# A Gelu table load moved behind two chunk copies, and the norms' reciprocal roots computed on another engine

**Trace summary.** One profiled execution on the slowest core, in us unless ns is written; L12 is line 12 of the kernel. 1 busy time (PEld: TensorE's weight loads), 2 busy tenths in 40 slices (PEclk: granted clock), 3 DMA queues, 4 the chain that ended last, 5 costly groups with the idle time before them and its releaser, 6 DMA issues.

```text
span 3716.4 us, 81394 instructions
## 1 busy us (share of the span) xinstructions
PE 3427.4 (92%) x28256; PEld 2860.2 (77%) x28256; DVE 2657.0 (71%) x5175; ACT 2139.9 (58%) x6607; POOL 1176.3 (32%) x992
## 2 busy tenths in 40 slices
PE   3888887899999999999999999999999999999997
PEld 2667666688878888877888788888788887878886
DVE  6555556777777777777777777777677778777773
ACT  2555555555656565656565565656565656565653
POOL 6111113332333333333333333323333334433330
PEclk9999999999999999999999999999999999999999
DMA  4000000000010000000000100000000001000001
GB/s 105 4 4 3 6 20 24 30 1 0 0 39 28 9 1 0 23 28 24 1 0 0 40 28 9 1 0 29 22 24 1 0 0 39 28 9 0 0 0 46
DMA packets 45078, 58.26 MB, mean 16 GB/s; under 512 B 15633, under 2 KB 32013, under 8 KB 44697
## 3 DMA queue, kind: packets, MB, share of 16 engines
q1 hardware_dynamic: 43288, 50.78, 4.4%
q0 software_dynamic: 1536, 4.20, 0.4%
HBM read 50.77 MB, written 4.19 MB: 15 GB/s over the span
## 4 chain that ended last, share of the span: by engine, by line
PE 36%; issue 35%; POOL 11%; ACT 10%; DVE 8%; DMA 0%; POOLq 0%; ACTq 0%; DVEq 0%; SPq 0%
PE S L572 5%; POOL qr L1480 5%; ACT Pr L883 4%; POOL qr L1491 4%; PE A L453 3%; PE A L455 3%; PE A L454 3%; PE A L630 3%; PE S L504 2%; PE T L530 2%; DVE qr L1186 2%; PE T L473 2%; PE O L550 1%; DVE nm L1145 1%; DVE t L1190 1%
## 5 line engine op out<-in xcount | busy, mean ns | idle before, releaser
L1480 POOL TENSOR_TENSOR qr<-qr,t 128x512 f32<-128x512 f32 x448 | 576.8, 1287 | 1364.3 <-DVE t L1190 1364.3
L883 ACT ACTIVATE Pr<-S,nm 128x128 f32<-128x128 f32 x1792 | 634.8, 379 | 568.4 <-DVE nm L1145 518.2
L453 PE MATMUL A<-Wh,xsh 128*128 128x512 f32 x1344 | 577.6, 430 | 8.5 <-ACT V L827 5.3
L455 PE MATMUL A<-Wh,xsl 128*128 128x512 f32 x1344 | 533.8, 397 | 0.0
L454 PE MATMUL A<-Wl,xsh 128*128 128x512 f32 x1344 | 533.7, 397 | 0.0
L1491 POOL TENSOR_TENSOR qr<-qr,rn 128x512 f32<-128x512 f32 x384 | 389.4, 1046 | 235.5 <-DVE rn L1095 235.5
L1145 DVE TENSOR_REDUCE nm<-S 128x8 f32<-128x1024 f32 x224 | 273.3, 1220 | 212.0 <-PE S L504 212.0
L572 PE MATMUL S<-OT,Wo 128*128 128x256 f32 x1792 | 414.9, 379 | 3.0 <-DVE OT L1250 2.1
L897 ACT ACTIVATE PT<-T 128x512 f32<-128x512 f32 x480 | 262.1, 595 | 238.7 <-PE T L530 237.6
L1186 DVE TENSOR_TENSOR qr<-raw,tab 128x512 f32<-128x512 f32 x448 | 385.0, 859 | 13.1 <-ACT raw L833 12.6
L883 ACT ACTIVATION_READ_ACCUMULATOR Pr<-S,nm 128x1 f32 x1792 | 390.3, 218 | 0.0
(11 more groups left out here) (144 smaller groups left out, 7880.2 us busy)
## 6 DMA issues: line engine op xcount, KB each, us to landing
Wraw<-in_l_wqkv SPq DMA_DIRECT2D x72, 256.0 KB, 2.8
W1raw<-in_l_w SPq DMA_DIRECT2D x6, 1364.0 KB, 5.9
Wo<-in_l_wo SPq DMA_DIRECT2D x6, 1024.0 KB, 5.5
W<-in_l_w SPq DMA_DIRECT2D x6, 640.0 KB
kept<-hT SPq DMA_DIRECT2D x8, 256.0 KB, 2.5
qr<-kept SPq DMA_DIRECT2D x1, 2048.0 KB, 8.9
tab<-in_tab_l SPq DMA_DIRECT2D x6, 256.0 KB, 3.3
Wraw<-in_wq SPq DMA_DIRECT2D x4, 256.0 KB, 5.9
```

Of the source, the lines that this page charges most:

```text
L453: mm(ps[:, :], xsh[:, k, toks], Wh[:, k, kind, cols], start=(k == 0 and b.q.kind == "L"), stop=False)
L455: last = mm(ps[:, :], xsl[:, k, toks], Wh[:, k, kind, cols], start=False, stop=(k == KD - 1))
L883: last = f(Pr[:, u % 2, e, a, t, :], S[:, e, a * SEQ + t * P:a * SEQ + (t + 1) * P], ACT.Exp, bias=nm[:, u % 2, i:i + 1], accum_out=rs[:, ...
L1480: p.tensor_tensor(chunk(slot), chunk(slot), t2[:, slot % 2, :], ALU.add).then_inc(g_add, 1)
```

**Old kernel.**

| | us | share of the span |
|---|---|---|
| median of the runs | 3717.45 | |
| the profiled execution's own time | 3718.3 | |
| its span | 3716.4 | 100% |
| TensorE matmul (PE) busy | 3427.4 | 92% |
| TensorE weight load (PEld) busy | 2860.2 | 77% |
| VectorE (DVE) busy | 2657.0 | 71% |
| ScalarE (ACT) busy | 2139.9 | 58% |
| GpSimd (POOL) busy | 1176.3 | 32% |

**Reference program.**

```python
def l2norm(t):
    return t / jnp.maximum(jnp.linalg.norm(t, axis=-1, keepdims=True), 1e-12)

def attn_layer(x, Wqkv, qs, ksc, Wo):        # 16 heads of 64
    q, k, v = jnp.split(x @ Wqkv, 3, -1)
    ...
    q = l2norm(q) * qs
    k = l2norm(k) * ksc
    ...                                      # rotary tables on q and k
    out = local_attention(q, k, v)           # softmax over a window of 64
    return out @ Wo

def ffn_layer(x, g, bln, W1, b1, W2, b2):
    ...                                      # layer norm
    a, gate = jnp.split(xn @ W1 + b1, 2, -1)
    return a * jax.nn.gelu(gate, approximate=False) @ W2 + b2
for i in range(6):
    x = attn_layer(shift_tokens(x), ...) + x
    x = ffn_layer(shift_tokens(x), ...) + x
```

**Modification.** The one-element Gelu that makes ScalarE load its Gelu table moves from in front of the copies of chunks 3 and 4 (and of qT, unit 2) to directly before the Gelus. The reciprocal square root of ssq was a chain of 11 small VectorE operations (a bit trick and three Newton iterations) after a clamp; now VectorE does only the clamp, and GpSimd raises the 128x32 tile to the power -0.5 in one operation. ssq has one buffer for each half, and VectorE waits for the power of the earlier body before it writes one.

```diff
--- before.py
+++ after.py
@@ -157,7 +157,7 @@
         t2 = sb("t2", [P, 2, HALF])
         qr = sb("qr", [P, TT, 2, INNER])
 
-        ssq = sb("ssq", [P, 4 * 8])
+        ssq = sb("ssq", [P, 2, 4 * 8])
         rn = sb("rn", [P, 2, 4 * 8])
         nt = sb("nt", [P, 4 * 8])
         minus_half = sb("minus_half", [P, 1])
@@ -238,11 +238,11 @@
         v_xs, v_kT, v_max, v_rec = sem("v_xs"), sem("v_kT"), sem("v_max"), sem("v_rec")
         v_rot, v_rn, v_ot, v_res = sem("v_rot"), sem("v_rn"), sem("v_ot"), sem("v_res")
         v_p, v_ln, v_xn, v_hid, v_out = sem("v_p"), sem("v_ln"), sem("v_xn"), sem("v_hid"), sem("v_out")
-        v_nrm, v_tab, v_emb, v_bG = sem("v_nrm"), sem("v_tab"), sem("v_emb"), sem("v_bG")
+        v_tab, v_emb, v_bG = sem("v_tab"), sem("v_emb"), sem("v_bG")
         v_aff = sem("v_aff")
 
         g_wl, g_w1l = sem("g_wl"), sem("g_w1l")
-        g_root = sem("g_root")
+        g_root, g_rn = sem("g_root"), sem("g_rn")
         g_add, g_rot = sem("g_add"), sem("g_rot")
 
         block = ctx.enter_context(nc.Block())
@@ -993,8 +993,6 @@
                 if b.a:
                     evac_p(b, 0)
                     exps(b, 1)
-                if ffn:
-                    warm_table(b, 0, ACT.Gelu)
                 if b.q:
                     evac_chunk(b, 3)
                     evac_chunk(b, 4)
@@ -1003,6 +1001,7 @@
                 if start and b.a:
                     cut_qkv(*later[1])
                 if ffn:
+                    warm_table(b, 0, ACT.Gelu)
                     gelus(b, 0)
                     gelus(b, 1)
                     gelus(b, 2)
@@ -1178,7 +1177,8 @@
                 dve.wait_ge(a_q, NCH * b.n_q + c + 1)
                 if b.q.kind == "L":
                     i = slot % 4
-                    v.tensor_reduce(ssq[:, i * 8:(i + 1) * 8], sq[:, slot % 2, :].rearrange("p (h d) -> p h d", d=DH),
+                    dve.wait_ge(g_rn, least(2 * (b.n_q - SEQS) + half - 1))
+                    v.tensor_reduce(ssq[:, half, i * 8:(i + 1) * 8], sq[:, slot % 2, :].rearrange("p (h d) -> p h d", d=DH),
                                     axis=AX.X, op=ALU.add)
 
                 dve.wait_ge(pe_tk, UNITS * b.n_a + (2 * (half + 1) if b.a else 0))
@@ -1197,11 +1197,8 @@
                 if b.q.kind == "G":
                     return
                 m = b.n_q - SEQS
-                link = chain(v_nrm, N_NEWTON * (2 * m + half))
                 dve.wait_ge(v_rot, 8 * b.n_q + 4 * half + 4)
-                dve.wait_ge(g_rot, least(8 * m + 4 * half - 4))
-                link(v.tensor_scalar(ssq[:, :], ssq[:, :], 1e-24, None, ALU.max))
-                newton(ssq[:, :], rn[:, half, :], nt[:, :], link).then_inc(v_rn, 1)
+                v.tensor_scalar(ssq[:, half, :], ssq[:, half, :], 1e-24, None, ALU.max).then_inc(v_rn, 1)
 
             def centre(b):
                 n = b.n_ln
@@ -1479,13 +1476,23 @@
                 pool.wait_ge(v_rot, 8 * b.n_q + slot + 1)
                 p.tensor_tensor(chunk(slot), chunk(slot), t2[:, slot % 2, :], ALU.add).then_inc(g_add, 1)
 
+            def norms(b, half):
+
+                if b.q.kind == "G":
+                    return
+                m = b.n_q - SEQS
+                pool.wait_ge(v_rn, 2 * m + half + 1)
+                pool.wait_ge(g_rot, least(8 * m + 4 * half - 4))
+                p.tensor_tensor(rn[:, half, :], ssq[:, half, :], minus_half[:, 0:1].to_broadcast((P, 4 * 8)),
+                                ALU.pow).then_inc(g_rn, 1)
+
             def scale_qk(b, slots):
 
                 if b.q.kind == "G":
                     return
                 for slot in slots:
                     half, i = slot // 4, slot % 4
-                    pool.wait_ge(v_rn, 2 * (b.n_q - SEQS) + half + 1)
+                    pool.wait_ge(g_rn, 2 * (b.n_q - SEQS) + half + 1)
                     x = chunk(slot).rearrange("p (h d) -> p h d", d=DH)
                     pool.wait_ge(g_add, 8 * b.n_q + slot + 1)
                     p.tensor_tensor(x, x, rn[:, half, i * 8:(i + 1) * 8, None].to_broadcast((P, 8, DH)),
@@ -1523,6 +1530,7 @@
                 if start and b.a:
                     cut_qkv(*later[1])
                 if b.q:
+                    norms(b, 0)
                     scale_qk(b, (0, 1, 2, 3))
                 if later and not start:
                     cut_qkv(*later[0])
@@ -1537,6 +1545,7 @@
                 if b.q:
                     add_turned(b, 6)
                     add_turned(b, 7)
+                    norms(b, 1)
                     scale_qk(b, (4, 5, 6, 7))
                 if later and not start:
                     cut_qkv(*later[2])
```

**Effect.** Faster: a run takes 1.7% less time than it did.

| | before | after |
|---|---|---|
| median of the runs, us | 3717.47 | 3653.66 |
| lowest and highest, us | 3715.19, 3717.50 | 3652.76, 3657.20 |
| span of the profiled execution, us | 3716.4 | 3650.9 |
| granted TensorE clock over the span, share of full | 0.980 | 0.989 |

The ratio is 0.9832, with a 95% interval of 0.9815 to 0.9849: 63.8 us faster. 3671 us were forecast, with a range of 3645 to 3712.

What follows compares the result with a forecast made beforehand. TensorE was taken to bound the local layers, with ScalarE's copy into PT limiting what the move gains: 0.95 us a step times 48 steps is 46 us, so 3717 - 46 = 3671 us, range 3645 to 3712.

Steps and rivals of the forecast that it cites:

- The wait before the second up-projection group shrinks by about 1.5 us: TensorE's wait for the bank ScalarE empties into raw, 1.75 us each, loses the 1.28 and 0.20 us moved away.
- ScalarE's copy of the transposed probabilities into PT becomes the limit, and 0.75 to 1.15 us a step stay; 0.95 taken: Before the O products: 0.5 us of slack at the PT copy, plus ScalarE's regained idle time, sets the gain per step.
- The upper end: The 1.15 us a step of gain, with ScalarE's idle time between the Gelus put at 0.66 us.
- The sum, 48 steps times 0.95 us, 46 us: Whole-run gain: 0.95 us a step over 8 sequences and 6 layers, 46 us, from 3717 to 3671.
- its only recurring one: TensorE's wait before the second up-projection group, claimed its only recurring wait in the later two thirds: 66.4 us over 38 steps.
- The Newton steps leave VectorE beside TensorE's work, and bring nothing of themselves: VectorE loses some 3 us in each half, beside TensorE's work; this only lets unit 2's maxima come early enough for ScalarE.
- The power costs between 1 and 8.6 us, and GpSimd has room: GpSimd's power of 32 columns takes 1 to 8.6 us; 1364 us idle before the adds, and scaled chunks are wanted late.
- The 8.6: Estimated long end in us of GpSimd's 32-column power, by 0.26 us a column.
- Slower if the power holds up VectorE: A long GpSimd power delays VectorE's SBUF operations and chunk adds, about 1.5 us a step beyond the gain, near 3745 us; slower: chance 0.12.

**Why the prediction was right, and where its size was off.**

The main cause is the move of the Gelu table load. The change took the kernel from 3717 to 3654 us, 64 us; the move alone took it to 3665 us, 52 of them. The power alone took 6 us off, and on top of the move 12. A step below is the work on one sequence in one layer, and an ordinary step stands for the 43 steps that remain without the first four and the three longest, as the median of those in which the clock does not fall.

- *The wait before the second up-projection group shrinks by about 1.5 us.* TensorE waited there for the bank that ScalarE empties behind the table load. Right: 66.4 us over 38 steps became 9.0, so 1.51 us a step.
- *ScalarE's copy of the transposed probabilities into PT becomes the limit, and 0.75 to 1.15 us a step stay; 0.95 taken.* The mechanism was right, and the size taken too large for an ordinary step. TensorE now waits 0.67 us for that copy in the step looked at and 30.6 us over 38 steps; ordinary steps went from 61.92 to 61.29 us, 0.63 us. With the move alone they went to 61.15 us, a gain of 0.77, just inside the range; the power took 0.14 us of it. With both table loads left out of the kernel and a square in place of the Gelu the wait was gone and the step took 60.58 us. The upper end had counted all of ScalarE's idle time between the Gelus, 0.66 us on the mean, as gain. The step that was read had 0.27, and that is the better guide: part of the mean came from steps in which TensorE ran at half clock and kept ScalarE waiting (the longest such wait was 1.7 us).
- *The sum, 48 steps times 0.95 us, 46 us.* This is the term that was mis-sized: the gain was 63.8 us, since the sum left two things out. The larger is the clock. In 15 of 43 steps of the kernel before (without the first four and the three longest), TensorE's granted clock fell to 1.2 GHz for a stretch, and such a step took 63.5 us instead of 61.9. All of these falls but the first began 0.5 to 1.4 us after the wait of 1.75 us had ended. With both halves of the change the clock fell in 1 of the 43, with the move alone also in 1, and with the power alone, where the wait stays, in 16. With the table load between the two copies, where the wait is 0.79 us, it fell in 3, all where a layer begins. The 14 falls fewer make about 20 us. The forecast had before it a mean clock of 0.98, and did not ask where the missing 0.02 lay. The smaller is the beginnings of the layers, about 17 us. TensorE's wait in front of up-projection was called its only recurring one, but in the same 2400 us TensorE also stands idle six times, 14.5 us in all, before transposes of q and k, two times at each of three beginnings of a layer (the profile names no releaser); with both halves of the change that is 9.2 us.
- *The Newton steps leave VectorE beside TensorE's work, and bring nothing of themselves.* Right in ordinary steps, where the power costs 0.14 to 0.16 us instead; wrong at the start of the layers. The first four steps took 267.3 us with both halves and 274.0 with the move alone; at the place read there VectorE set the pace, and its maxima came over 4 us earlier. The three longest steps took 201.1 against 208.2, and why the power shortens those was not found.
- *The power costs between 1 and 8.6 us, and GpSimd has room.* Right: 5.43 us. The 8.6 rests on 0.26 us a column, which is what two columns leave of 0.70 us beside a fixed 0.18 (an add took 1.29 us for 512 columns and 2.40 for 1024); measured were 0.16 us for each further column. The power delays the scaling of the chunks by about 3 us, and TensorE did not wait for these in an ordinary step. It was not free, though: TensorE waits 0.23 us a step for VectorE's low part of the normalised activations (8.8 us over 38 steps with either kernel that has the power, 0.3 before and 0.8 with the move alone), and that is the 0.14 to 0.16 us. What makes VectorE that little later was not taken apart.
- *Slower if the power holds up VectorE.* It did not happen by the power itself. While it ran from 617.12 to 622.55 us in the kernel after, VectorE's operations with two inputs from SBUF took their usual time, two products of 128x512 in 1.29 us. What grew is the pair of products that scales P, when it meets GpSimd's multiplications, which now come later: 2.84 us at 1979.01 instead of 1.29. TensorE lost nothing there: its lag of 0.17 us behind the kernel with the move alone does not grow in the rest of the step.

Two errors partly cancelled: 0.95 us a step was half as much again as the 0.63 measured, and the clock (about 20 us) and the layers' beginnings (17 us) were not in the sum.

**What to carry to other kernels.**

Look at an in-order engine's list for work that sits in front of a copy that frees another engine's bank, and move it to just before its first use; then find the next thing that this row delivers, since that sets how much of the move stays. Where the mean granted clock is below full, cut the trace by step and look for two kinds of steps that do the same work in different times: a short wait may cost its own length and, in some of the steps, nearly as much again at half clock. A sum of listed waits is no price, either: two kernels whose waits added up to the same differed by 0.34 us a step, and a wait listed as 0.79 us cost 1.06 us from start to start. A step of the steady state is not the whole: the engine that has slack in it may set the pace where a loop or layer begins.

**What the runs showed of the hardware.**

- The granted clock fell to half behind a wait of 1.75 us, 0.5 to 1.4 us after TensorE had started again, and in only 14 of the 43 steps read (a fifteenth had its fall elsewhere); two steps with the same work and the same wait, one after the other, differed in it. Why was not tried.
- GpSimd's power of a 128x32 tile takes 5.43 us (5415 to 5433 ns over 96), that of 128x2 takes 0.70 us.
- A VectorE operation on SBUF can be held until GpSimd's running operation ends. In the kernel with the move alone one of 128x4 elements took 1.96 us, from 629.28 to 631.24, where 0.16 us is usual, and GpSimd's subtraction ran from 628.85 to 631.23. It is not only operations with two inputs: the first of the Newton operations, a shift of 128x32 with one input, took over 0.8 us in 59 of its 96 runs in the kernel before, 1.13 us on the median, and ended 0.03 to 0.04 us after GpSimd's operation; alone it takes 0.18. By the Trainium skill (GPSIMD Engine Reference, "Specifications") the two engines share SBUF interfaces and contend when a VectorE instruction has two SBUF inputs or runs in a 2-port performance mode. This trace agrees for GpSimd's two-input arithmetic against VectorE's two-input operations; in which mode the shift ran, no view tells. The power, which also has two inputs, did not hold up two-input operations in the stretch that was read: six of them between 617.56 and 621.7 us took their usual time.
- A table load takes 1.28 us every time (97 in each trace whose kernel has the loads). The Trainium skill (ScalarE: Activation LUTs, "What ACT_TABLE_LOAD costs") gives 1283 ns for it, and the trace agrees; it adds 1.38 us of draining at each switch, and here the one-element operation starts 1.29 us after the load did (1968.50 to 1969.79) and the load starts 0.02 us after the operation before it ended, so nothing of that kind shows on either side of it.
